# Three parts of a mixture of experts as one program instead of three, with the zero-expert terms moved out of the placement

## What was changed

The three blocks of `experts` become one block, in which every engine goes through the parts in a loop; semaphores that were made once per block are now made per part, and the buffer of the loaded rows `xs` has a further dimension by parity of the part. Explicit waits stand between the parts. The zero-expert terms of all 16 groups are added in the expert parts (4, 6 and 6 groups), none in `place`. The weights of experts 0 and 1 are loaded at the end of `route`, and in `place` the clearing of old semaphores on the sync engine stands ahead of the weight loads. The next part's scatters are issued at a faster rate, and their end is told to the sync engine as soon as it is reached. In attention one more dummy row set is written for the third part's slots.

```diff
-TRASH = [FIRST[1] * P, 0]
-NTRASH = len(TRASH)
+TRASH = [FIRST[1] * P, FIRST[2] * P, 0]
 BATCHES = [list(range(FIRST[p] // TT, (FIRST[p] + PARTS[p] - 1) // TT + 1)) for p in range(NPARTS)]
 FLIGHT = 3
-ZTO = [(FIRST[p] + PARTS[p]) // TPB for p in range(1, NPARTS)] + [NT // TPB]
-ZFROM = [PARTS[0] // TPB + 1] + ZTO[:-1]
+GROUPS_OF = [list(range(FIRST[p] // TPB, (FIRST[p] + PARTS[p]) // TPB)) for p in range(NPARTS)]
+ZTERMS = [GROUPS_OF[2], GROUPS_OF[0], GROUPS_OF[1]]
...
+def load_weights(sp, a, w_in, w_ld, e, m):
+
+
+    if m == 0:
+        sp.dma_start(w_in[:, e % 2, 0, :].rearrange("p (f c) -> p f c", f=FC),
+                     a["L0_ffn_w1"].rearrange("e (f p) c -> e p f c", p=P)[e]).then_inc(w_ld[0][e % 2], 16)
+    else:
+        sp.dma_start(w_in[:, e % 2, 1, :].rearrange("p (c f) -> p c f", c=KC),
+                     a["L0_ffn_w2"].rearrange("e (c p) f -> e p c f", p=P)[e]).then_inc(w_ld[1][e % 2], 16)
+
+
+def route(nc, a, d, k, r, w_in, w_ld, ps, out, scat):
...
+                def weights(t):
+                    if t == NB - 1:
+                        for e in range(2):
+                            for m in range(2):
+                                load_weights(sp, a, w_in, w_ld, e, m)
+
+                blocks((0, load), (2, tables), (2, store), (1, weights))
...
-                w1_v = a["L0_ffn_w1"].rearrange("e (f p) c -> e p f c", p=P)
-                w2_v = a["L0_ffn_w2"].rearrange("e (c p) f -> e p c f", p=P)
-                for e in range(E):
-                    q = e % 2
-                    if e >= 2:
-                        sp.wait_ge(tr_done, 4 * (e - 2) + 2)
-                    sp.dma_start(w_in[:, q, 0, :].rearrange("p (f c) -> p f c", f=FC), w1_v[e]).then_inc(w_ld[0][q], 16)
-                    if e >= 2:
-                        sp.wait_ge(tr_done, 4 * (e - 2) + 4)
-                    sp.dma_start(w_in[:, q, 1, :].rearrange("p (c f) -> p c f", c=KC), w2_v[e]).then_inc(w_ld[1][q], 16)
-                    if e == 1:
-
-                        for done in retired:
-                            sp.sem_clear(done)
+                for done in retired:
+                    sp.sem_clear(done)
+                for e in range(2, E):
+                    for m in range(2):
+                        sp.wait_ge(tr_done, 4 * (e - 2) + 2 * (m + 1))
+                        load_weights(sp, a, w_in, w_ld, e, m)
...
-                left = list(range(EARLY, PARTS[0]))
-                for n in range(ZFIRST):
-                    for _ in range(2):
-                        if left:
-                            scatter_tile(pool, d, r, left.pop(0), scat)
-                    add_zero_terms(pool, zb, ov, n, 0, z_done, z_st)
-                assert not left
+                for t in range(EARLY, PARTS[0]):
+                    scatter_tile(pool, d, r, t, scat)
                 scattered(pool, 0, scat)
-                for q in range(2):
-                    pool.wait_ge(z_st[q], 16 * len(range(q, ZFIRST, 2)))
...
+        xs, ys, gm = sb("xs", [P, 2, 2, CE]), sb("ys", [P, YR, C]), sb("gm", [P, YR, C])
...
+        def due(p, i):
+            return len(later[p]) if i == NPAIR[p] - 1 else min(len(later[p]), -(-(i + 1) * len(later[p]) * 10 // (NPAIR[p] * 7)))
+
+        def z_from(p):
+            return sum(len(ZTERMS[o]) for o in range(p))
+
+        def z_at(p, i):
+
+            n = i // 2
+            return (z_from(p) + n, ZTERMS[p][n]) if i % 2 == 0 and n < len(ZTERMS[p]) else None
...
+                for p in range(NPARTS):
+                    sp.sem_inc(y_done[p], 2)
+                used = []
+                for p in range(NPARTS):
+                    def load(t, q):
+                        sp.dma_start(xs[:, p % 2, q, :], xv[p][bass.ds(t, 1)].rearrange("o p c -> (o p) c")).then_inc(x_ld[p][q], 16)
+
+                    def body(t, q, i):
+                        sp.wait_ge(tx_done[p], t + 1)
+                        sp.wait_ge(meta_done[p], t + 1)
+                        load(t + 2, q)
+
+                    if p > 0:
+                        sp.wait_ge(x_ready, p)
+                    if p > 1:
+                        sp.wait_ge(tx_done[p - 2], 2 * used[p - 2] + 2)
+                        sp.wait_ge(meta_done[p - 2], 2 * used[p - 2] + 2)
+                    load(0, 0)
+                    load(1, 1)
+                    used.append(pairs_used(sp, p))
+                    pairs(sp, p, used[p], body)
...
+                    if p > 0:
+                        pe.wait_ge(xt_done[p - 1], 2 * used[p - 1] + 2)
+                    turn_x(0, 0, 0)
+                    if p > 0:
+                        pe.wait_ge(silu_done[p - 1], 2 * used[p - 1] + 1)
+                    up(0, 0)
+                    turn_x(1, 1, 0)
+                    if p > 0:
+                        pe.wait_ge(y_done[p - 1], 2 * used[p - 1] + 2)
+                        apart(pe)
+                    used.append(pairs_used(pe, p))
+                    pairs(pe, p, used[p], body)
...
+                    copy_w1(0, 0)
+                    copy_x(0)
+                    copy_w1(1, 1)
+                    if p > 0:
+                        with act.If(used[p - 1] > 0):
+                            act.wait_ge(down_done[p - 1], 2 * used[p - 1])
+                            apart(act)
+                    silu(0, 0)
+                    copy_x(1)
+                    used.append(pairs_used(act, p))
+                    pairs(act, p, used[p], body)
...
+                    def weigh(t, q):
+                        dve.wait_ge(down_done[p], t + 1)
+                        if t >= YR:
+                            dve.wait_ge(add_done[p][q], 16 * ((t - YR) // 2 + 1))
+                        elif p > 0:
+                            dve.wait_ge(added, p)
+                        dve.tensor_tensor(ys[:, t % YR, :], py[:, q, 0:C], gm[:, t % YR, :], ALU.mult).then_inc(y_done[p], 1)
+
+                    def body(t, q, i):
+                        meta(t + 2)
+                        weigh(t, q)
+
+                    meta(0)
+                    meta(1)
+                    used = pairs_used(dve, p)
+                    for i in range(NPAIR[p]):
+                        pair(dve, i, used, body)
+                        if z_at(p, i):
+                            zero_terms(dve, k, r, zb, *z_at(p, i), z_done, z_st)
...
+                    used = pairs_used(pool, p)
+                    n, told = 0, not later[p]
+                    for i in range(NPAIR[p]):
+                        pair(pool, i, used, body)
+                        if n == len(later[p]) and not told:
+                            scattered(pool, p + 1, scat[p])
+                            pool.nop(nofuse=True).then_inc(x_ready, 1)
+                            told = True
+                        while n < due(p, i):
+                            scatter_tile(pool, d, r, later[p][n], scat[p])
+                            n += 1
+                        if z_at(p, i):
+                            add_zero_terms(pool, zb, ov, *z_at(p, i), z_done, z_st)
+                    assert told
+                    with pool.If(used > 0):
+                        for q in range(2):
+                            pool.wait_ge(add_done[p][q], 16 * used)
+                        apart(pool)
                     for q in range(2):
-                        pool.wait_ge(add_done[q], 16 * used)
-                    apart(pool)
-                if later:
-                    scattered(pool, half + 1, scat)
-                    for q in range(2):
-                        pool.wait_ge(z_st[q], 16 * len(range(q, len(terms), 2)))
+                        pool.wait_ge(z_st[q], 16 * len(range(q, z_from(p + 1), 2)))
+                    pool.nop(nofuse=True).then_inc(added, 1)
```

More of the change, by code:

```diff
@@ L184, in build @@
             scat = [ctx.enter_context(nc.semaphore(f"scat{q}")) for q in range(FLIGHT)]
+            w_in = c2.enter_context(nc.sbuf_tensor("w_in", [P, 2, 2, FC * C], F32))
+            w_ld = [[ctx.enter_context(nc.semaphore(f"w{m}{q}")) for q in range(2)] for m in range(2)]
             zb = k["wc"][:, :, :, :].rearrange("p b k c -> p (b k) c").rearrange("p (q j) c -> p q j c", q=2)
-            route(nc, a, d, k, r, ps, out, scat)
+            route(nc, a, d, k, r, w_in, w_ld, ps, out, scat)
             with ExitStack() as c3:
@@ L189, in build @@
                     "w1t": [P, E, KC, F], "w2t": [P, E, FC, C]}.items()}
-                place(nc, a, d, k, r, w, zb, ps, out, scat, retired)
-                for h in range(NPARTS):
-                    experts(nc, d, k, r, w, zb, ps, out, h)
+                place(nc, a, k, r, w, w_in, w_ld, d, ps, scat, retired)
+                experts(nc, d, k, r, w, zb, ps, out)
 def load_rows(sp, d, n, m, ks, qs, ld):
@@ L798, in attention @@
         m_t = sb("m_t", [HG * TT, MROWS, P], BF16)
-        zero, trash = sb("zero", [P, NTRASH, CE]), sb("trash", [P, NTRASH], I32)
+        zero, trash = sb("zero", [P, NPARTS, CE]), sb("trash", [P, NPARTS], I32)
```

(146 more changed lines are left out.)

138 lines of the change are left out of this document (25 added, 113 removed).

## What the kernel has to compute

```python
logits = jnp.einsum('btd,ed->bte', x, gate_w) + expert_bias
topk_logits, topk_idx = jax.lax.top_k(logits, TOP_K)
topk_w = jax.nn.softmax(topk_logits, axis=-1)
onehot = jax.nn.one_hot(topk_idx, E_TOT, dtype=x.dtype)
w = jnp.einsum('btk,btke->bte', topk_w, onehot)
w_ffn = w[..., :E_FFN]
w_zero = jnp.sum(w[..., E_FFN:], axis=-1)
h = jax.nn.silu(jnp.einsum('btd,efd->btef', x, w1))
y = jnp.einsum('btef,edf->bted', h, w2)
out = jnp.einsum('bte,bted->btd', w_ffn, y) + w_zero[..., None] * x
...
h = _layernorm(x, axis=-1) * (1 + cb) + sb
x = x + gb * _L0_ffn_ref(h, ...)
```

## Baseline

| | before |
|---|---|
| median of 3 runs | 2794.07 us (2793.2 to 2794.93) |
| profiled execution | 2799.72 us, span 2798.0 us |
| PE busy | 2536.4 us (91%) |
| DVE busy | 1906.6 us (68%) |
| ACT busy | 1671.1 us (60%) |
| POOL (GpSimd) busy | 745.2 us (27%) |
| DMA | 271.22 MB, mean 97 GB/s |
| indirect adds of the experts, POOL L1766 | 122, mean 1591 ns |
| indirect scatters, POOL L1229 | 128, mean 1004 ns |
| loads of slot rows, xs | 128, 131.0 KB each, 2.1 us to land |

### Profiler output for the unedited kernel

One profiled execution on the slowest core, in us unless ns is written; L12 is line 12 of the kernel. 1 busy time (PEld: TensorE's weight loads), 2 busy tenths in 40 slices (PEclk: granted clock), 3 DMA queues, 4 the chain that ended last, 5 costly groups with the idle time before them and its releaser, 6 DMA issues. The chain is left out here.

```text
span 2798.0 us, 46776 instructions
## 1 busy us (share of the span) xinstructions
PE 2536.4 (91%) x16092; PEld 1312.3 (47%) x16093; DVE 1906.6 (68%) x3194; ACT 1671.1 (60%) x2989; POOL 745.2 (27%) x692
## 2 busy tenths in 40 slices
PE   6985899999999999999999999999676579879898
PEld 4553233333333333333333333332265479779788
DVE  5985888878878878878888888781066556445433
ACT  2655037777777777777777777778532245435444
POOL 2544300111011011011011011011046747636533
PEclk8998579999999999999999999999887689989999
DMA  5798901541550451452353244000286666546434
GB/s 168 215 250 221 148 16 36 103 73 56 104 100 20 90 101 29 81 101 38 72 101 48 62 77 62 17 17 14 79 237 188 177 149 127 96 82 114 82 63 63
DMA packets 214886, 271.22 MB, mean 97 GB/s; under 512 B 27280, under 2 KB 176304, under 8 KB 212272
## 3 DMA queue, kind: packets, MB, share of 16 engines
q1 hardware_dynamic: 175408, 221.01, 35.8%
q0 software_dynamic: 32160, 41.57, 8.7%
q10 hardware_dynamic: 7136, 6.32, 0.7%
HBM read 136.30 MB, written 131.74 MB: 96 GB/s over the span
## 5 line engine op out<-in xcount | busy, mean ns | idle before, releaser
L1073 DVE TENSOR_REDUCE mxc<-ps 128x2 f32<-128x1024 f32 (+4 forms) x1168 | 1297.8, 1148 | 294.9 <-PE ps L981 182.6
L1054 ACT ACTIVATE probs<-ps 128x512 f32<-128x512 f32 (+1 forms) x2240 | 1184.3, 588 | 401.7 <-PE ps L1011 371.9
L1011 PE MATMUL ps<-qs,ks 99*128 99x512 bf16 (+3 forms) x2560 | 736.5, 350 | 6.5 <-ACT probs L1054 4.5
L981 PE MATMUL ps<-ks,qs 96*128 96x512 bf16 (+3 forms) x2560 | 696.7, 362 | 48.4 <-PEq L262 35.3
L1027 PE MATMUL ps<-probs,vs 128*32 128x512 f32 (+3 forms) x5120 | 600.0, 541 | 1.2 <-issue 0.5
L1011 PEld LDWEIGHTS ps<-qs,ks 99*128 99x128 bf16 x2560 | 216.1, 97 | 606.7 <-ACT probs L1054 461.2
L939 POOL TENSOR_SCALAR_AFFINE_SELECT probs<-probs 128x512 f32<-128x512 f32 x256 | 162.2, 634 | 993.3 <-ACT probs L1054 993.3
L981 PEld LDWEIGHTS ps<-ks,qs 96*128 96x128 bf16 x2560 | 240.7, 99 | 262.2 <-DVE mxc L1073 61.8
L1665 PE MATMUL ps<-x_t,w_at 128*128 128x128 f32 x2000 | 253.1, 281 | 9.3 <-ACT x_t L1696 8.4
L1665 PEld LDWEIGHTS ps<-x_t,w_at 128*128 128x128 f32 x2000 | 248.6, 197 | 22.1 <-issue 14.0
L1766 POOL DMA_INDIRECT out<-ys,idx x122 | 194.1, 1591 | 227.9 <-DMA out<-ys,idx 109.4
(11 more groups left out here) (172 smaller groups left out, 1830.2 us busy)
## 6 DMA issues: line engine op xcount, KB each, us to landing
ks<-k_parts SPq DMA_DIRECT2D x96, 256.0 KB, 13.0
qs<-q_parts SPq DMA_DIRECT2D x96, 256.0 KB, 14.6
xs<-slot_x SPq DMA_DIRECT2D x128, 131.0 KB, 2.1
v_ones<-vout SPq DMA_DIRECT2D x64, 256.0 KB, 3.5
vs<-v_ones SPq DMA_DIRECT2D x16, 1024.0 KB, 26.2
attn_t<-o_sb SPq DMA_DIRECT2D x64, 256.0 KB, 3.1
slot_x<-zero SPq DMA_DIRECT2D x24, 655.0 KB, 9.6
q_parts<-parts SPq DMA_DIRECT2D x96, 128.0 KB, 2.5
```

The source lines that it names most:

```text
L981: ins = pe.matmul(o[:, h, :], qs[r][0:SROWS, h0 + h, i * P:(i + 1) * P], ks[r][0:SROWS, h0 + h, 512 * c:512 * c + w], start=first, stop=no ...
L1011: ins = pe.matmul(o[:, h, :], ks[r][0:SROWS + MROWS, h0 + h, j * P:(j + 1) * P], qs[r][0:SROWS + MROWS, h0 + h, J * QJ + lo:(J + 1) * QJ], ...
L1054: act.activation(probs[:, (NKT * r + m) % NPB, h0:h0 + nh, 0:QJ - lo], st_view(r, s), ACT.Exp, scale=DH ** -0.5).then_inc(exp_done, 1)
L1073: dve.tensor_reduce(mxc[:, h0:h0 + nh, i, c], red_view(u, at), AX_X, ALU.max).then_inc(red_done, 1)
```

## Measured

The kernel now needs 2.2% less time.

| | before | after |
|---|---|---|
| median | 2794.02 us | 2732.09 us (2731.16 to 2737.99, 4 runs) |
| ratio after to before | | 0.9783, 95% interval 0.9766 to 0.98 |
| profiled execution / span | 2799.72 / 2798.0 us | 2731.9 / 2730.0 us |
| PE busy | 2536.4 us (91%) | 2522.9 us (92%) |
| POOL busy | 745.2 us (27%) | 745.8 us (27%) |

The change makes the kernel 62 us faster; the forecast was 2748 us, in a range of 2728 to 2765. The work is the same (PE busy 0.5% less, the bytes equal): what went are stretches in which TensorE had nothing to do. The profiled execution of before is 5.7 us slower than its median, so the two spans are 68.0 us apart and the medians 62. In that trace TensorE stops once inside part 0, for 4.7 us (8.41 us instead of 3.73 between the products with w2 at 2386.04 and 2394.45, while ScalarE waits 5.28 us for a releaser that the profile calls only "remote").

What follows compares the result with a forecast made beforehand. Not arithmetic but DMA traffic in the placement and waits at the seams were taken as limits, with TensorE the limit inside parts. 2794 - 16 (placement) - 20 - 15 (seams) + 5 (delayed adds) = 2748 us, range 2728 to 2765.

Steps and rivals of the forecast that it cites:

- The seams: Between expert parts: one program with next rows already loaded saves 20 and 15 us, leaving 9 to 12 us between adds.
- the early rows: At the part boundaries: in one program the next part's rows are already loaded, so TensorE goes on at once.
- The clock: At the part boundaries: TensorE goes on without falling to the lower clock; no separate size given.
- The placement: Stage before the expert parts, bound by DMA traffic: ends near 2243 instead of 2259 to 2262, 16 us saved.
- the third expert's load: In the placement: asked for at 2217.60 before, behind the clearing; 6.3 MB loaded after it need 25 us.
- the early weight load: 2.1 MB of weights move from the placement into the routing; the remaining 9 MB would need 35 us.
- The clearing: In the placement: clearing of semaphores now stands first but still takes about 10 us.
- Zero terms beside the experts: Inside the parts: seven more groups, mostly in slack; 5 us charged for adds delayed behind their transfers.
- strongest rival: Parts 0 and 1: GpSimd falls behind, seams stay, 7 groups cost 3 us each; about 2800 us; chance of slower 0.03.

## Looking back

### Why the prediction was right, and where its terms were off

The main cause of the measured 62 us is that TensorE no longer stands still between stages: 33.7 us of it at the two seams between expert parts (31.8 and 27.5 us from the last product with w2 to the next part's first, now 13.1 and 12.5), and 23.4 us in the placement of weights and slots (57.6 us, now 34.2). These lengths are from two traces whose spans are 68 us apart. With the parts put back into three blocks, and all else as changed, the kernel took 2768.5 us instead of 2732.1; with the zero terms of 7 groups put back into the placement it took 2760.2 us.

- **The seams, forecast 35 us, measured 33.7.** The step was that in one program the next part's rows are already there and only the pipeline fills again. Size and mechanism were right, but it takes two parts of the change at once. With the three blocks and the faster scatters the gaps add up to 61.2 us (59.3 before); with one program and the old rate of scatters to 47.0 us and a time of 2755.1 us; with both to 25.6. A block ends only when the last add has landed, which with three blocks and the faster scatters started 15.3 us behind TensorE; and without the faster rate the last rows of the next part are scattered after the last adds, and TensorE waits 16.3 us for them. The prediction named the early rows but put no price on the rate.
- **The clock, forecast to stay up, did so only in part.** Over the first seam the granted clock was 0.85 after and 0.56 before, over the second 0.69 and 0.60. After 20 us without work 16 products with w1 took 3.75 us, at the lower of the two levels (1.2 against 2.4 GHz), and 1.95 in the running part; in the changed kernel the 16 after 3 us without work still took 3.25, and at the second seam one set of 16 took 3.75. The clock gave little: from the next part's first transpose to its first product with w2 it took 10.0 and 8.1 us before and 8.1 and 8.9 after, so at most 1.1 of the 33.7 us lie there and the other 32.6 ahead of the transpose. The Trainium skill, in "TensorE: Matmul & The Clock Gate", Part 1, says that the throttled state is the default and that activity releases it; the traces agree so far as the clock was low after 20 us without work and high in the running part.
- **The placement, forecast 16 us, measured 23.4: this term was mis-sized.** The forecast took DMA traffic as the one limit, placed the third expert's load at about 2214 us and gave the early weight load a part. The traffic is a limit: with all 7 transfers but only two groups computed on VectorE the placement was still 55.5 us, with the DMA engines 0.97 busy. But with a quarter of the traffic and all the computing it was 49.1 us, since the terms stand between the slot positions on VectorE and wait for buffers. With the terms put back whole and the first weights still loaded ahead, the DMA engines were only 0.86 busy (0.99 before) and the stage still took 57.6 us. Two limits stood there, and taking the terms out removed both. The early load was worth 0.9 us, less than the intervals can tell (2733.0 us without it), and with the terms in place neither it nor the earlier clearing made any difference to the stage, 57.64 us as before. The clearing, taken as 10 us, took 4.1 us (68 clears from 2202.4 to 2206.5; 10.0 us before), the third expert's load then waited 3.0 us for TensorE's transposes, and it came at 2209.6, not 2214.
- **Zero terms beside the experts, forecast to cost 5 us, cost nothing that shows.** Putting 7 groups back into the placement left 5, 4 and 0 groups in the parts instead of 4, 6 and 6, and changed the parts from 160.6, 168.4 and 115.8 us to 161.5, 167.9 and 115.7 and the two seams together from 25.6 us to 26.2. The prediction's strongest rival had GpSimd fall behind in parts 0 and 1 and keep the seams as they were. GpSimd does fall behind, to 14.3 us after TensorE at the end of part 0, and inside the part that does not stop TensorE. At the first seam it costs a little: the sync engine waits 4.8 us for GpSimd's word before it loads the first rows of part 1, and TensorE stands 3.1 us for them. At the second seam, where GpSimd is 4.8 us behind, TensorE's first transpose comes 1.5 us sooner.
- **Why the time came out 16 us below the forecast.** 7.4 us are the placement's and 5 the zero terms' charge; the seams gave 1.3 less than forecast. The rest is an estimate from one trace each: part 1 was 2.5 us shorter, and part 0 8.2, of which 5.7 can be the excess of the profiled execution of before over its median. The changed kernel's trace has no stops inside the parts; what causes those of the kernel before was not tried.

The DMA landing times bear on the placement too. There an add of 0.5 MB landed after 11.0 us in the median before (11.9 at most), and after 17.0 at most when the five last adds came without waiting; beside the experts after 6.9 at most. With a quarter of each transfer, 0.13 MB, an add in the placement still took 6.8 us in the median (3.0 to 7.1), as long as a whole one beside the experts in the same run (6.2). So the landing time does not go by the size; how busy the DMA engines are counts as well. The Trainium skill, in "DMA: Bandwidth & Descriptors", "Latency and other measured facts", puts the DMA fixed cost down to the round trip to the memory and makes it smaller under lighter load; these times go the same way, but no run here separates that round trip from the wait for a DMA engine.

### What to carry to other kernels

A boundary between program blocks costs the lag of the slowest helper engine, the landing of its last write with the crossing itself, and the refill of the whole pipeline (15.3, 11.3 and 10.1 us of a gap of 36.8 with three blocks and the faster scatters); joining the blocks spares most of it but the refill, and only if the next block's input is also ready early, so move its producer ahead at the same time. Measure such a gap on the engine that limits the stage, since a trailing engine's rows can show a gap too long or too short. When a side job is moved out of a stage, ask which limits it sets there at once (traffic, a slot in another engine's order, buffers): removing half of it may leave the other limit standing, as a quarter of the traffic still left 49.1 of 57.6 us.

### What was not expected

- Traffic (55.5 us with two groups computed) and order (49.1 us with a quarter of the traffic) in the placement combine to 57.6 us, close to the larger one and far from the sum of the two excesses over 34.2 us (21.3 and 14.9).
- 2.1 MB of weights, loaded inside the placement instead of ahead of it, cost 1.5 us there: the same stretch then moved 300 GB/s instead of 258.
- GpSimd ending part 0 14.3 us behind TensorE costs little in the one program (TensorE stands 3.1 us for the first rows of part 1). With three blocks a like lag, 15.3 us, stands in the gap, which was 36.8 us, longer than the 31.8 of the kernel before.
- The pipeline's refill is not spared: from the first load of part 1 to its first product with w2 it took 10.1 us with three blocks and 10.3 in the one program.
